# A residual stack of four conditioned layers: a second slot for the rounded W0, and another order of the operations and first loads

## The chip, the cores and the metric

The kernel runs on one core of a Trainium2 chip. Its engines are TensorE (PE, with PEld for its weight loads), VectorE (DVE), ScalarE (ACT), GpSimd (POOL) and SyncE (SP), which issues nearly all transfers. The metric is the device time of one execution in microseconds; lower is better.

## The reference

There are 128 samples of 128 tokens by 512 features, in fp32. Each sample has its own subject (of 8), category (of 64), language (of 9) and delta_t. Cut to what matters:

```
x = x + (x @ W0[subject]^T + b0[subject])                      # layer 0
x = x + rotate(x, amplitudes ** delta_t, frequencies * delta_t)  # layer 1, pairs of tokens
x = x + (x @ W2[category] + b2[category])                      # layer 2
h = relu(x @ W1[language] + b1[language])                       # layer 3
y = x + h @ Wup[language] + bup[language]
x = x + normalise(y) * gamma[language] + beta[language]
```

## The kernel before, in words

The program sorts the samples by subject, so that W0 (1 MB) is loaded once per subject: for the first sample and at seven later ones, called switches here. For each sample it loads x (256 KB, transposed), W2 (1 MB), W1 (256 KB) and a row of biases that is spread over the partitions.

Products with 512 columns are made in a split form: a value is rounded to fp32r (`_hi`) and what is left is kept too (`_lo`). Three groups of four matmuls are then summed: hi by hi, lo by hi, hi by lo. GpSimd first adds the identity to the diagonal of W0 and W2 (`fold_w0`, `fold_w2`), so that the residual comes with the product. ScalarE makes the `_hi` of the weights, x and x2T; VectorE makes the `_lo` of W0, W2 and x2T, GpSimd that of x and h.

One step of the loop over the sorted samples s has on TensorE: the first part of layer 0 for sample s + 1 (`l0_front`), layer 2 for s (`l2`), the rest of layer 0 for s + 1 (`l0_back`), the transposes of x3 (`transpose_x3`), the second product of layer 3 for s - 1 (`up`), the rotation of s + 1 (`rotate`) and the first product of layer 3 for s (`down`). On VectorE a step makes x2T_lo and w2_lo (`rest_of_x2T`, `rest_of_w2`), `mix` for the next rotation, and then: `centre` for s - 2 in place in PSUM, `finish_l2` (x3), `finish_norm` for s - 2 (the output tile yb), `finish_l0` (x1 of s + 1) and `add_x3` for s - 1, whose sum of the row ScalarE and GpSimd wait for. GpSimd's `add_beta` (x3 plus a row of the beta table, two inputs in SBUF) is released by `add_x3`. VectorE's w2_lo has both inputs in SBUF too; x1, x3, centre, norm, add_x3 and x2T_lo read one of theirs from PSUM.

The order on each engine is the order of the code. Waits are semaphores. An engine's sequencer works through its instructions in order, register loads from the table `ids` (TENSOR_LOAD and the register instructions behind it, printed as ISA) among them. SyncE has one queue: a transfer that waits holds back those behind it. Before, W0 has one rounded copy, so that ScalarE's rounding of the next subject's W0 waits for the last layer 0 of the previous one (`l0_done`, `x1_made`), and VectorE's w0_lo (`rest_of_w0`) ends a step.

Of the kernel before, what the change touches and what calls it, by code (L numbers as in the profile page):

```python
# [4 lines left out]
fp32 = mybir.dt.float32  # L5
# [13 lines left out]
def conditioned_residual_stack(  # L19
# [29 lines left out]
    PERIOD, AHEAD = 12, 4  # L49

    ctx = ExitStack()
    with ctx:
# [20 lines left out]
        ids = sb("ids", [1, 6 * B], i32)  # L73
# [6 lines left out]
        b0_in = sb("b0_in", [P, D])  # L80
        w0_hi = sb("w0_hi", [P, WD], fp32r)
        w0_lo = sb("w0_lo", [P, WD], fp32r)
        b0_sb = sb("b0_sb", [P, D])
# [57 lines left out]
        bias_sum = b2_in[1]  # L141

# [11 lines left out]
        beta_made = sem("beta_made")  # L154
        beta_stored = sem("beta_stored")
# [31 lines left out]
        b0_made = sem("b0_made")  # L187
# [41 lines left out]

        def is_first(eng, s):  # L230
            return eng.value_load(ids[0:1, bass.ds(4 * B + s, 1)], min_val=0, max_val=1)  # L231

# [3 lines left out]
        def diagonal_of(tile):  # L236

            return bass.AP(tile[:, :].tensor, 0, [[WD, P], [D + P, C], [1, P]])

# [8 lines left out]
        def _(sp):  # L248
# [5 lines left out]
            sp.sem_inc(b0_made, 1)  # L254
# [9 lines left out]
            def fetch_w0(sub):  # L264
                sp.dma_start(w0_in[:, :], W0T[bass.ds(sub, 1)].rearrange("o p c d -> p (o c d)")).then_inc(w0_loaded, 16)
                sp.dma_start(b0_in[:, :], b0[bass.ds(sub, 1)].rearrange("o d -> (o d)").partition_broadcast(P))\
                    .then_inc(w0_loaded, 16)
# [24 lines left out]
            def load_b2(s, k, j):  # L292

                sample = sample_of(sp, s) if k > 0 else 0
# [23 lines left out]
            fetch_w0(sp.value_load(irows[0:1, B:B + 1], min_val=0, max_val=S - 1))  # L318
# [9 lines left out]
            sp.wait_ge(ids_made, 2)  # L328
            load_x(1, 1, 1)
            sp.dma_start(wup_sb[:, :], Wup.rearrange("p l d -> p (l d)")).then_inc(wup_loaded, 16)  # L330
            load_w2(1, 1, 1)
            load_x(2, 2, 2)
            sp.wait_ge(bias_stored, 16)
            load_b2(0, 0, 0)
            load_b2(1, 1, 1)
            load_w1(1, 1, 1)
            load_w2(2, 2, 2)
            load_w0(1)
            load_x(3, 3, 3)
            load_w0(2)  # L340
            load_w0(3)
            sp.wait_ge(beta_made, 1)
            sp.dma_start(beta_rows, beta_in[0:L, :]).then_inc(beta_stored, 16)
# [694 lines left out]
```

## Time and profile before

| | us |
|---|---|
| median of 3 runs | 1192.44 |
| lowest, highest | 1184.87, 1194.69 |
| the profiled execution | 1197.32 |
| its span, first to last instruction | 1195.5 |

The profile page gives busy time by engine, TensorE's granted clock as a share of 2.4 GHz, the chain of work that ended last and the costliest groups of instructions. In the rows "[3.98 <-DMA b_in<-b]" means that the engine was idle for 3.98 us before the first instruction of the row, and what released it. Names are the program's without their numbers: w_in is w0_in or w2_in, ps_l is ps_l0 or ps_l2, x is any of x1 and x3. L741 is w2_lo, L724 w0_lo, L446 add_beta, L928 the matmuls of layer 2 that need w2_lo, L896 those of layer 0 that need w0_lo, L938 the transposes.

### The profile page before, as it was taken

What the parts mean: (1) busy time and instruction counts of PE and PEld (TensorE: products, weight loads), DVE (VectorE), ACT (ScalarE), POOL (GpSimd) and SP (SyncE); (2) the same over time, 40 slices, a digit from 0 to 9 for tenths busy, and PEclk for the clock granted to TensorE, in tenths of its full rate; (3) what the DMA queues carried; (4) which work ended last, traced back from release to release, by engine and by line L of the source; (5) the groups of instructions that cost most, each with busy time, mean ns of one, the idle gap of its engine ahead of it and who ended that gap; (6) DMA issues with size and microseconds to landing.
All of it is one profiled execution on the core that took longest, in us unless ns stands there. A gap on an engine that the chain in (4) does not pass through costs nothing.

```text
span 1195.5 us, 29696 instructions
## 1 busy us (share of the span) xinstructions
PE 1127.0 (94%) x6040; PEld 941.5 (79%) x6040; DVE 916.2 (77%) x1345; ACT 799.7 (67%) x1828; POOL 771.7 (65%) x793
## 2 busy tenths in 40 slices
PE   4879999999899999899998899999999999999996
PEld 2668878888788878788887788878887888788884
DVE  5757777877778787778787777777877778778786
ACT  3646666777677766667776676766676677667774
POOL 6256676666666676666675666766766666666664
PEclk8879999999899999999999899999998999989999
DMA  7777786878777778767768776788678677868772
GB/s 257 280 281 231 230 276 188 260 237 269 241 240 247 234 229 275 260 215 251 243 225 274 244 245 218 245 279 246 223 232 292 222 235 253 277 219 252 243 253 79
DMA packets 96847, 289.90 MB, mean 242 GB/s; under 512 B 11406, under 2 KB 12046, under 8 KB 78828
## 3 DMA queue, kind: packets, MB, share of 16 engines
q1 hardware_dynamic: 95756, 287.22, 73.7%
q14 instruction: 175, 1.43, 0.4%
q8 instruction: 52, 0.85, 0.3%
q10 hardware_dynamic: 864, 0.40, 0.1%
HBM read 253.74 MB, written 33.84 MB: 241 GB/s over the span
## 4 chain that ended last, share of the span: by engine, by line
PE 41%; SPq 34%; issue 15%; DMA 5%; DVE 2%; POOL 1%; ACT 1%; ACTq 0%; DVEq 0%; POOLq 0%
SPq L219 7%; PE ps_l L879 5%; PE ps_hT L948 5%; SPq L231 5%; PE ps_l L918 4%; PE ps_l L928 4%; PE ps_l L922 4%; PE ps_mix L907 4%; PE ps_l L896 4%; SPq L222 3%; SPq L234 3%; DMA b_in<-b 3%; SPq L225 2%; SPq L228 2%; PE ps_l L883 2%
## 5 line engine op out<-in xcount | busy, mean ns | idle before, releaser
L741 DVE TENSOR_TENSOR w_lo<-w_in,w_hi 128x1024 fp32r<-128x1024 f32 x256 | 313.4, 1265 | 0.0
L446 POOL TENSOR_TENSOR x<-x,beta_sb 128x512 f32<-128x512 f32 x128 | 175.2, 1369 | 165.8 <-DVE ps_y L776 150.1
L533 ACT ACTIVATE w_hi<-w_in 128x1024 fp32r<-128x1024 f32 x256 | 255.8, 1046 | 15.6 <-PE ps_l L922 14.9
L578 ACT ACTIVATE x3T<-ps_x3T,minus_bup 128x128 f32<-128x128 f32 x512 | 146.5, 368 | 84.1 <-PE ps_x3T L938 84.0
L416 POOL TENSOR_TENSOR w_in<-w_in,ident 128x512 f32<-128x512 f32 x128 | 164.6, 1286 | 54.8 <-DMA w_in<-W 54.6
L756 DVE TENSOR_TENSOR x2T_lo<-ps_mix,x2T_hi 128x512 fp32r<-128x512 f32 x128 | 88.4, 691 | 116.6 <-ACT x2T_hi L540 116.6
L422 POOL TENSOR_TENSOR x_lo<-x_in,x_hi 128x512 fp32r<-128x512 f32 x128 | 165.9, 1296 | 7.0 <-ACT x_hi L505 4.7
L879 PE MATMUL ps_l<-w_hi,x_hi 128*128 128x512 f32 x512 | 157.6, 432 | 6.3 <-issue 5.8
L433 POOL TENSOR_TENSOR rstd<-var_eps,minus_half 128x1 f32<-128x1 f32 x128 | 147.5, 1153 | 18.9 <-POOL var_eps L428 0.2
L907 PEld LDWEIGHTS ps_mix<-mix,x 128*128 128x128 f32 x1024 | 126.6, 194 | 34.3 <-issue 34.3
L948 PE MATMUL ps_hT<-x3T,w_in 128*128 128x128 f32 x1024 | 141.9, 284 | 10.9 <-ACT x3T L578 10.9
L907 PE MATMUL ps_mix<-mix,x 128*128 128x128 f32 x1024 | 144.3, 285 | 5.5 <-DVE x L749 5.5
L928 PE MATMUL ps_l<-w_lo,x2T_hi 128*128 128x512 f32 x512 | 139.7, 392 | 4.8 <-DVE w_lo L741 4.7
L763 DVE TENSOR_TENSOR x<-ps_l,b_in 128x512 f32<-128x512 f32 x128 | 88.5, 691 | 68.1 <-PE ps_l L928 68.0
L948 PEld LDWEIGHTS ps_hT<-x3T,w_in 128*128 128x128 f32 x1024 | 130.0, 199 | 12.8 <-issue 12.8
L918 PE MATMUL ps_l<-w_hi,x2T_hi 128*128 128x512 f32 x512 | 139.7, 395 | 0.0
L896 PE MATMUL ps_l<-w_lo,x_hi 128*128 128x512 f32 x512 | 138.2, 392 | 0.0
L922 PE MATMUL ps_l<-w_hi,x2T_lo 128*128 128x512 f32 x512 | 137.0, 389 | 0.0
L428 POOL TENSOR_SCALAR var_eps<-square_sum 128x1 f32<-128x1 f32 x128 | 46.8, 366 | 138.2 <-ACT squares L565 137.0
L498 ACT ACTIVATE ps_diag<-ident,cos 128x128 f32<-128x128 f32 x128 | 47.7, 372 | 125.8 <-DVE mix L718 125.3
L776 DVE SCALAR_TENSOR_TENSOR ps_y<-ps_y,x 128x512 f32<-128x512 f32 x128 | 89.5, 699 | 45.5 <-PE ps_y L961 45.5
L928 PEld LDWEIGHTS ps_l<-w_lo,x2T_hi 128*128 128x128 f32 x512 | 95.0, 188 | 28.6 <-DVE w_lo L741 9.7
(108 smaller groups left out, 1917.5 us busy)
## 6 DMA issues: line engine op xcount, KB each, us to landing
w_in<-W SPq DMA_DIRECT2D x128, 1024.0 KB, 6.3
x_in<-xT SPq DMA_DIRECT2D x128, 256.0 KB, 4.8
w_in<-W SPq DMA_DIRECT2D x128, 256.0 KB, 2.7
b_in<-bias_rows SPq DMA_DIRECT2D x128, 256.0 KB, 5.8
out<-yb SPq DMA_DIRECT2D x128, 256.0 KB, 5.3
w_in<-W0T SPq DMA_DIRECT2D x8, 1024.0 KB, 5.0
wup_sb<-Wup SPq DMA_DIRECT2D x1, 2560.0 KB, 9.4
gamma_sb<-gamma SPq DMA_DIRECT2D x1, 2560.0 KB, 9.9
```

The source lines that it names most:

```text
L416: pool.tensor_tensor(diagonal_of(w2_in[s % WB]), diagonal_of(w2_in[s % WB]), ident[:, :].unsqueeze(1).broadcast_to([P, C, P]), ALU.add).th ...
L422: pool.tensor_tensor(x_lo[s % 2][:, :], x_in[s % XB][:, :], x_hi[s % 2][:, :].bitcast(fp32), ALU.subtract).then_inc(x_lo_made, 1)
L446: pool.tensor_tensor(x3[s % X3B][:, :], x3[s % X3B][:, :], beta_sb[:, bass.ds(lang * D, D)], ALU.add)\
L533: act.activation(w2_hi[:, halves[n]], w2_in[s % WB][:, halves[n]], ACT.Copy).then_inc(w2_hi_made, 1)
L741: dve.tensor_tensor(w2_lo[:, half], w2_in[s % WB][:, half], w2_hi[:, half].bitcast(fp32), ALU.subtract).then_inc(w2_lo_made, 1)
L879: pe.matmul(ps_l0[:, :], x_hi[s % 2][:, c * N:(c + 1) * N], w0_hi[:, c * D:(c + 1) * D], start=(c == 0), stop=False)
L896: mm = pe.matmul(ps_l0[:, :], x_hi[s % 2][:, c * N:(c + 1) * N], w0_lo[:, c * D:(c + 1) * D], start=False, stop=(c == C - 1))
L907: mm = pe.matmul(ps_mix[:, c * N:(c + 1) * N], x1[:, c * P:(c + 1) * P], mix[:, :], start=True, stop=True)
L918: pe.matmul(ps_l2[:, :], x2T_hi[:, c * N:(c + 1) * N], w2_hi[:, c * D:(c + 1) * D], start=(c == 0), stop=False)
L922: mm = pe.matmul(ps_l2[:, :], x2T_lo[:, c * N:(c + 1) * N], w2_hi[:, c * D:(c + 1) * D], start=False, stop=False)
L928: mm = pe.matmul(ps_l2[:, :], x2T_hi[:, c * N:(c + 1) * N], w2_lo[:, c * D:(c + 1) * D], start=False, stop=(c == C - 1))
L948: mm = pe.matmul(ps_hT[:, :], w1_in[s % 2][:, c * A:(c + 1) * A], x3T[:, c * N:(c + 1) * N], start=(c == 0), stop=(c == C - 1))
```

## The change

- w0_hi and b0 have two slots, which the subjects use in turn; b0 is loaded straight into its slot and ScalarE's copy of it goes. ScalarE rounds the next W0 in front of w2_hi and no longer waits for layer 0; VectorE makes w0_lo right after w2_lo, in the step before its use. w0_lo itself keeps one slot, and TensorE waits for mix (behind w0_lo on VectorE) before the matmuls that read it.
- SyncE asks for W0 five steps ahead instead of four and before the output's store; two of its three register loads for W0 are made at switches alone. GpSimd's fold of W0 moves ahead of add_beta.
- VectorE's order within a step is new: w2_lo's first half before x2T_lo, x3 and x1 in front of centre, norm right behind centre.
- TensorE's columns of w0_hi come from a register, which adds a register load per step; the load for the language moves from ahead of layer 0 to behind layer 2. ScalarE makes the diagonal for mix after w2_hi.
- At the start x_lo of sample 0 and beta minus bup move to VectorE, two of the five parts of W_up's rest move to GpSimd, and W_up, gamma and beta are asked for earlier. The first sample's bias no longer goes through DRAM.

```diff
-            def rest_of_w0(s, first):
-
-                with dve.If(first):
-                    ordinal = ordinal_of(dve, s)
-                    dve.wait_ge(l0_done, s)
-                    split_w0(0, ordinal)
-                    split_w0(1, ordinal)
+            def rest_of_w0(s, first):
+
+                with dve.If(first):
+                    ordinal, slot = ordinal_of(dve, s), slot_of(dve, s)
+                    split_w0(0, ordinal, slot)
+                    split_w0(1, ordinal, slot)
...
                 with act.If(first):
-                    ordinal = ordinal_of(act, s)
+                    ordinal, slot = ordinal_of(act, s), slot_of(act, s)
                     act.wait_ge(w0_folded, ordinal)
-                    act.wait_ge(l0_done, s)
-                    act.wait_ge(x1_made, s)
-                    convert_w0()
+                    convert_w0(slot)
...
             for s in range(B):
+                rest_of_w2(s, 0)
                 rest_of_x2T(s)
-                rest_of_w2(s, 0)
+                first, slot = (is_first(dve, s + 1), slot_of(dve, s + 1)) if s < LAST else (None, None)
                 rest_of_w2(s, 1)
                 if s < LAST:
+                    rest_of_w0(s + 1, first)
                     make_mix(s + 1)
                 if s == 0:
-                    for n in range(3):
-                        rest_of_wup(n)
-                first = is_first(dve, s + 2) if s < LAST - 1 else None
+                    rest_of_wup(1)
+                finish_l2(s)
+                if s < LAST:
+                    finish_l0(s + 1, slot)
+                if s == 0:
+                    rest_of_wup(2)
                 if s == 2:
                     dve.wait_ge(gamma_loaded, 16)
                 if s >= 2:
                     centre(s - 2)
-                finish_l2(s)
-                if s >= 2:
                     finish_norm(s - 2)
-                if s < LAST:
-                    finish_l0(s + 1)
...
                 if s >= 1:
                     add_x3(s - 1)
-                if s < LAST - 1:
-                    rest_of_w0(s + 2, first)
...
             def load_w0(s):
 
-                first, sub, ordinal = is_first(sp, s), subject_of(sp, s), ordinal_of(sp, s)
+                first = is_first(sp, s)
                 with sp.If(first):
+                    sub, ordinal, slot = subject_of(sp, s), ordinal_of(sp, s), slot_of(sp, s)
                     sp.wait_ge(w0_lo_made, 2 * ordinal)
-                    sp.wait_ge(b0_made, ordinal)
-                    fetch_w0(sub)
+                    fetch_w0(sub, slot)
...
+                if k < LAST - 3:
+                    load_x(s + 4, k + 4, j + 4)
+                if k < LAST - 4:
+                    load_w0(s + 5)
                 if k >= 2:
                     store_out(s - 2, j - 2)
-                if k < LAST - 3:
-                    load_x(s + 4, k + 4, j + 4)
-                    load_w0(s + 4)
...
             for s in range(B):
-                lang_before = language_of(pe, s - 1) if s >= 1 else None
                 if s < LAST:
-                    l0_front(s + 1)
+                    l0_front(s + 1, slot)
                 l2(s)
+                here = language_offset(pe, s - 1) if s >= 1 else None
                 if s < LAST:
-                    l0_back(s + 1)
+                    l0_back(s + 1, slot)
+                if s < LAST - 1:
+                    slot = slot_of(pe, s + 2)
                 transpose_x3(s)
```

How this changes the rows of an engine, at the two places that matter below. VectorE in one step, from mix to add_x3 before (mix, then the flag of W0 and the language, centre, x3, norm, x1, add_x3):

```order
L718 SCALAR_TENSOR_TENSOR mix<-signed_swap,sin,ps_diag 128x128
L231 TENSOR_LOAD ids
L231 ISA x2
L228 TENSOR_LOAD ids
L228 ISA x2
L784 ISA
L784 SCALAR_TENSOR_TENSOR ps_y<-ps_y,neg_mean,gamma_sb 128x512
L763 TENSOR_TENSOR x_1<-ps_l,b_in 128x512
L795 SCALAR_TENSOR_TENSOR yb<-ps_y,rstd,x_3 128x512
L749 TENSOR_TENSOR x<-ps_l,b_sb 128x512
L776 SCALAR_TENSOR_TENSOR ps_y,y_sum<-ps_y,x_0 128x512
```

And with the change, from mix to x2T_lo of the next step (mix, x3, x1, the language's offset, centre, norm, add_x3, the first half of w2_lo, x2T_lo):

```order
L755 SCALAR_TENSOR_TENSOR mix<-signed_swap,sin,ps_diag 128x128
L802 TENSOR_TENSOR x_1<-ps_l,b_in 128x512
L785 ISA
L785 TENSOR_TENSOR x<-ps_l,b_sb 128x512
L232 TENSOR_LOAD ids
L232 ISA x2
L823 ISA
L823 SCALAR_TENSOR_TENSOR ps_y<-ps_y,neg_mean,gamma_sb 128x512
L834 SCALAR_TENSOR_TENSOR yb<-ps_y,rstd,x_3 128x512
L815 SCALAR_TENSOR_TENSOR ps_y,y_sum<-ps_y,x_0 128x512
L777 TENSOR_TENSOR w_lo<-w_in,w_hi 128x1024
L792 TENSOR_TENSOR x2T_lo<-ps_mix,x2T_hi 128x512
```

Centre stands behind x1 and a register load, norm follows centre at once, and w2_lo follows add_x3 at once; x1 has got a register instruction of its own.

TensorE from the last matmuls of layer 2 to the first of `up`, before:

```order
L928 MATMUL ps_l<-w_lo,x2T_hi 128x512 x4
L890 MATMUL ps_l<-w_hi,x_lo 128x512 x2
L896 MATMUL ps_l<-w_lo,x_hi 128x512 x4
L938 MATMUL ps_x3T<-ident,x_0 128x128 x4
L958 ISA
```

With the change:

```order
L962 MATMUL ps_l<-w_lo,x2T_hi 128x512 x4
L232 TENSOR_LOAD ids
L232 ISA x2
L922 MATMUL ps_l<-w_hi,x_lo 128x512 x2
L930 MATMUL ps_l<-w_lo,x_hi 128x512 x4
L238 TENSOR_LOAD ids
L238 ISA x2
L972 MATMUL ps_x3T<-ident,x_2 128x128 x4
L992 ISA
```

The language's register load stands between layer 2 and the rest of layer 0, and that of the slot between layer 0 and the transposes. Before, the one load stood ahead of layer 0's first matmuls.

## Rows read from the trace of the kernel before

**Rows 1.** Page, part 1: busy time of each engine.

```profile
PE 1127.0 (94%) x6040; PEld 941.5 (79%) x6040; DVE 916.2 (77%) x1345; ACT 799.7 (67%) x1828; POOL 771.7 (65%) x793
```

**Rows 2.** Busy time in four stretches, columns in the first line.

```profile
core 0: us, PE busy (x) PEld busy (x) DVE busy (x) ACT busy (x) POOL busy (x), PEclk, DMA share, GB/s
...
59.96:78.41 18.45, 12.33 (x47) 9.96 (x48) 6.99 (x11) 6.05 (x14) 10.12 (x12) 0.63 0.83 314
...
298.10:313.30 15.20, 11.62 (x49) 9.25 (x47) 10.99 (x13) 8.51 (x18) 11.69 (x12) 0.78 0.71 247
313.30:414.55 101.25, 101.25 (x565) 86.01 (x564) 80.38 (x121) 71.86 (x169) 68.20 (x71) 1.00 0.74 237
...
476.82:491.27 14.45, 10.76 (x48) 8.62 (x47) 10.33 (x13) 8.80 (x18) 11.15 (x12) 0.88 0.85 289
```

**Rows 3.** TensorE's timeline: start us, us, instruction, idle before and releaser.

```profile
78.41 0.60 PE L938 MATMUL ps_x3T<-ident,x 128*128 128x128 f32 x4
...
1182.56 0.63 PE L938 MATMUL ps_x3T<-ident,x 128*128 128x128 f32 x4 [0.94 <-DVE x L763]
```

**Rows 4.** Timeline at the switch at 480 us; last, the waits.

```profile
476.42 1.29 POOL L410 TENSOR_TENSOR w_in<-w_in,ident 128x512 f32<-128x512 f32 x1 [3.98 <-DMA b_in<-b]
...
480.28 2.00 ACT L509 ACTIVATE w_hi<-w_in 128x1024 fp32r<-128x1024 f32 x2 [3.02 <-DVE x L749]
...
POOL x L446 <- issue: 15.5, 1, 15.5
```

**Rows 5.** VectorE's timeline in an undisturbed step.

```profile
571.82 2.35 DVE L741 TENSOR_TENSOR w_lo<-w_in,w_hi 128x1024 fp32r<-128x1024 f32 x2
574.09 0.34 DVE L718 SCALAR_TENSOR_TENSOR mix<-signed_swap,sin,ps_diag 128x128 f32<-128x128 f32 x1
```

**Rows 6.** Timeline of the step at 427 us, three engines.

```profile
427.29 3.45 DVE L741 TENSOR_TENSOR w_lo<-w_in,w_hi 128x1024 fp32r<-128x1024 f32 x2
...
427.36 2.30 POOL L446 TENSOR_TENSOR x<-x,beta_sb 128x512 f32<-128x512 f32 x1
...
423.64 0.60 PE L938 MATMUL ps_x3T<-ident,x 128*128 128x128 f32 x4
...
429.80 0.61 PE L928 MATMUL ps_l<-w_lo,x2T_hi 128*128 128x512 f32 x2
430.79 0.73 PE L928 MATMUL ps_l<-w_lo,x2T_hi 128*128 128x512 f32 x2 [0.38 <-DVE w_lo L741]
...
431.82 1.08 PE L896 MATMUL ps_l<-w_lo,x_hi 128*128 128x512 f32 x4
432.74 0.60 PE L938 MATMUL ps_x3T<-ident,x 128*128 128x128 f32 x4
```

**Rows 7.** SyncE: a register load, duration ns min/median/max, first and last start.

```profile
L222 SPq TENSOR_LOAD <-ids x127: 261/264/1058, 34.6 to 1155.9; - x127
```

**Rows 8.** The language's register load, columns as in rows 7.

```profile
L228 PEldq TENSOR_LOAD <-ids x128: 295/303/1134, 41.5 to 1184.6; - x128
...
L228 DVEq TENSOR_LOAD <-ids x128: 297/306/1094, 57.7 to 1188.3; - x128
L228 DVEq FUSED_REGOPS  x128: 183/183/183, 58.1 to 1188.6; - x128
```

**Rows 9.** VectorE's timeline at the end.

```profile
1187.12 0.76 DVE L784 SCALAR_TENSOR_TENSOR ps_y<-ps_y,neg_mean,gamma_sb 128x512 f32<-128x512 f32 x1 [2.46 <-ACT squares L565]
1188.09 0.75 DVE L795 SCALAR_TENSOR_TENSOR yb<-ps_y,rstd,x 128x512 f32<-128x512 f32 x1 [0.20 <-POOL rstd L433]
1188.76 0.69 DVE L776 SCALAR_TENSOR_TENSOR ps_y<-ps_y,x 128x512 f32<-128x512 f32 x1
1189.36 0.14 DVE L776 DVE_READ_ACCUMULATOR ps_y<-ps_y,x 128x1 f32 x1
```

**Rows 10.** The load in 482 to 485 us, and ScalarE's timeline there.

```profile
L228 PEldq TENSOR_LOAD <-ids x1: 306/306/306, 483.9 to 483.9; - x1
...
482.71 1.12 ACT L578 ACTIVATE x3T<-ps_x3T,minus_bup 128x128 f32<-128x128 f32 x4
```

More of the change, by code:

```diff
@@ L349, in step @@
                     load_b2(s + 2, k + 2, j + 2)
+                if k < LAST - 3:
+                    load_x(s + 4, k + 4, j + 4)
+                if k < LAST - 4:
+                    load_w0(s + 5)
                 if k >= 2:
                     store_out(s - 2, j - 2)
[L352 to L354 removed]
                 if k < LAST - 1:
                     load_w1(s + 2, k + 2, j + 2)
[L358 to L362 removed]
+            for s in range(HEAD):
                 step(s, s, s)
[L364 removed]
+            with nc.Fori(HEAD, B - TAIL - PERIOD + 1, PERIOD, engines=[sp.engine]) as i:
                 for j in range(PERIOD):
[L366 to L367 removed]
+                    step(i + j, PERIOD, HEAD + j)
+            for s in range(B - TAIL, B):
                 step(s, s, s)
@@ L473, in _ @@
                     fold_w2(s + 2)
+                if s < LAST - 2:
+                    fold_w0(s + 3)
+                if s == 0:
+                    for n in range(3, len(wup_parts)):
+                        rest_of_wup(n)
                 if s == 1:
@@ L505, in round_x, with convert_w0 @@
                 act.activation(x_hi[s % 2][:, :], x_in[s % XB][:, :], ACT.Copy).then_inc(x_hi_made, 1)
-            def convert_w0():
-                for n, half in enumerate(halves):
-                    act.activation(w0_hi[:, half], w0_in[:, half], ACT.Copy).then_inc(w0_hi_made[n], 1)
-                act.activation(b0_sb[:, :], b0_in[:, :], ACT.Copy).then_inc(b0_made, 1)
+            def convert_w0(slot):
+                for n in range(2):
+                    act.activation(w0_hi[:, half_of(slot, n)], w0_in[:, halves[n]], ACT.Copy)\
+                        .then_inc(w0_hi_made[n], 1)
             def round_w0(s):
@@ L621, in _ @@
                     round_x(s + 2)
-                    make_diag(s + 2)
+                    round_w0(s + 2)
                 if s == 0:
-                    for n in range(2, len(wup_parts)):
+                    for n in range(3, len(wup_parts)):
                         round_wup(n)
@@ L748, in finish_l0 @@
                 dve.wait_ge(l0_done, s + 1)
[L749 removed]
+                dve.tensor_tensor(x1[:, :], ps_l0[:, :], b0_sb[:, bass.ds(slot * D, D)], ALU.add).then_inc(x1_made, 1)
             def rest_of_x2T(s):
@@ L950, in down, with up @@
                 mm.then_inc(hT_done, 1)
-            def up(s, lang):
-                y, here = ps_y[s % 2], bass.ds(lang * D, D)
+            def up(s, offset):
+                y, here = ps_y[s % 2], bass.ds(offset, D)
                 if s >= 2:
```

179 lines of the change are left out of this document (99 added, 80 removed).

## The prediction

> **What bounds the kernel now.** I read the page, then stretches with their granted clock, then one step on every engine. TensorE is busy 94% of the span [rows 1]. Twelve steps without a disturbance take 101.25 us, and TensorE is busy in all of it, at the full 2.4 GHz [rows 2]: 8.44 us a step, with no gap. The other 116 us or so lie elsewhere. The fourth transposes (sample 3) begin at 78.41 us, the last at 1182.56 [rows 3]; these 124 steps take 1104.2 us where 124 x 8.44 is 1046.6. So 58 us are lost inside the loop and the start lasts 78.4 us.
>
> I take the start of each sample's transposes as the step's mark, T. Seven steps, where the weights of a new subject come in, last 12.6 to 16.4 us; together they lose 42 us. The one shown lasts 14.45 us with TensorE at 88% clock [rows 2]. Its chain: GpSimd waits 3.98 us for W0 (the transfer was issued one step earlier), and ScalarE waits 3.02 us for x1, made from the last matmuls that read the only rounded W0 [rows 4]; x3T and TensorE's next matmuls are queued behind that rounding. The remaining 16 us are some 30 steps of 8.6 to 9.1 us, whose cause matters below.
>
> **The change, part by part.**
>
> *Subject switches.* The second slot takes away ScalarE's wait; the W0 transfer is issued about a step earlier, so GpSimd's wait goes too. ScalarE still needs 2.0 us for the two halves (the 0.61 us copy of b0 goes), in front of w2_hi. It has idle time there, so I cost it at nothing. VectorE's two w0_lo now stand between w2_lo and mix, and TensorE gets a new wait for mix before the last four matmuls of layer 0. w0_lo twice, at the price of w2_lo twice, and mix end 2.6 us after w2_lo (571.82 to 574.43 [rows 5]); the matmuls that need them follow w2_lo by 1.0 us [rows 6], or 1.3 with what comes below. So 1.3 us are lost per switch if GpSimd keeps out, 2.4 if one of its instructions gets between; I take 1.9 (bounds 1.0 and 3.0): 13 us instead of 42.
>
> *Start.* GpSimd waited 15.5 us for the beta table [rows 4], and the step up to 78.41 took 18.45 us, at 63% clock [rows 2]. Gamma and beta are now asked for before the steps' loads, and W_up before sample 1. Some 15 MB lie ahead of beta's end on the queue; at the 314 GB/s of that stretch [rows 2] beta lands near 50 us, before its first use. I put the mark of sample 3 at 67 us (bounds 63 and 75).
>
> *SyncE.* Two register loads per step leave its queue (0.26 us each for the load alone [rows 7], and its arithmetic), so W2 is asked for earlier. This removes late W2 as a reason for slow steps, worth at most those 16 us.
>
> *The new order on VectorE.* This term decides. Before, a step ran x1, add_x3, a wait for x2T_hi, x2T_lo, w2_lo twice in 2.35 us, mix, centre, x3, norm [rows 5]. add_beta on GpSimd (L446) is released by add_x3 and was done before w2_lo began. Now x1 is followed by centre, norm, add_x3 and at once w2_lo: add_beta is released exactly as w2_lo starts. What then happens is in the trace: w2_lo began at 427.29, add_beta at 427.36, the pair of w2_lo took 3.45 us instead of 2.35, add_beta 2.30, and TensorE restarted L928 at 430.79 [rows 6]. These two instructions shut each other out, one whole instruction at a time. x2T_lo between them reads PSUM and doesn't free anything.
>
> So the loop closes like this, from the end of layer 0's matmuls to the next end:
> - wait and address of x1: 0.18 us (0.11 before; x1 now computes its address after the wait)
> - x1 to centre: 0.76. The register load for gamma's offset stands behind x1's wait, so it can't run ahead: 0.306 + 0.183 [rows 8], and some 0.27 for the assertion, the gaps and centre's own address instruction. x1's own 0.61 is covered by it
> - centre to norm: 0.96; norm to add_x3: 0.67; add_x3 to its end: 0.74 [rows 9]. In the order before, x3 lay between centre and norm and hid that wait
> - w2_lo, add_beta, w2_lo: 3.45; to TensorE 0.05
> - from the third L928 to the end of L896: 2.11 (430.79 to 431.82 + 1.08) [rows 6].
>
> Sum 8.92 us (8.84 to 8.98), against 8.44. The same sum for the order before with add_beta in the way gives the slow steps it had: 423.64 to 432.74 is 9.10 [rows 6].
>
> *The register load on TensorE.* Before, it stood in front of layer 0's first matmuls, behind eight queued ones. Now one load stands between the last L928 and the next matmul (and one more before the transposes). When TensorE has just waited at the third L928, its queue is empty: two matmuls (0.34 + 0.23 us) cover a load that takes 0.303 us [rows 8] and, with its arithmetic and gaps as on VectorE, 0.64 to 0.80 until the next matmul. I take 0.28 us exposed, including the slower restart of the matmul behind a gap (bounds 0 and 0.40). That gives 9.2 us a step. That the load doesn't pass a wait is read from the trace: at 483 us it started at 483.9, when the last piece of x3T was ready (482.71 + 1.12) [rows 10].
>
> The Trainium skill, "TensorE: Matmul & The Clock Gate", section "Architectural detail: the array is 16× 32×32, not 1× 128×128", gives TensorE a queue of 64 instructions with a window that pulls weight loads ahead. If waits sat in that queue, the load would be hidden and the step would be 8.92 us; the trace speaks against it with the 483.9 above.
>
> **Sum.** 67 + 117 x 9.2 + 7 x (9.2 + 1.9) - 0.7 (the last step has no layer 0) + 12.9 from the last mark to the end of the span + 1.8 around the span = 1235 us. The profiled execution of before took 1197.3 (span 1195.5), the median is 1192.4. Against the first the terms are: start -11, switches -29, slow steps -16, new steady step +94 (124 x 0.76). I add nothing for before's 4.9 us over its median, since it comes from disturbances that this sum replaces: 1235.
>
> **Rivals.**
> 1. *The register load is hidden, VectorE's chain still closes the loop*: 8.92 us a step. For it: the load needs only 0.3 us. Against it: the 483.9 [rows 10]. 1235 - 124 x 0.28 = 1200 us: no change.
> 2. *The other side: TensorE stays the bound.* Without a wait the third L928 begins 6.61 us after T (429.80 + 0.45 - 423.64 [rows 6]), so w2_lo's second half has until 6.56. My chain ends at 6.92 (0.16 to the end of L896, then 0.18 + 0.76 + 0.96 + 0.67 + 0.74 + 3.45): 0.36 us decides. TensorE would never wait if GpSimd came to add_beta only after w2_lo (then the pair takes 2.35), or if centre's register load ran ahead. 67 + 117 x 8.46 + 7 x 10.4 + 14 = 1144 us (1135 to 1165). For it: VectorE is busy 77%, and both W0 and W2 arrive earlier. Against it: the pair with add_beta between at 427.29, and an order that asks for add_beta there in every step.
> 3. *The clock falls at the switches.* A gap of 1.9 us comes on top of 0.7 us of waits per step. The switches shown had a mean clock of 0.88 over 14.45 us and 0.78 over 15.20 [rows 2]: 3.5 and 6.7 us at 1.2 instead of 2.4 GHz, which cost half of that. Seven times 1.7 to 3.4 us is 12 to 24 more: 1247 to 1259, and up to 1290 if it falls in other steps too.
> 4. *The change doesn't do what it says*: W0's rounding could still be late. GpSimd's fold and the transfer have more than a step now, so I give it nothing of its own.
>
> The Trainium skill, "SBUF — State Buffer", section "Who interferes with whom", says that an instruction without a second SBUF input never meets GpSimd. By it x1, centre and norm can't be slowed, and the whole loss must show in w2_lo and w0_lo.
>
> **Chances and numbers.** 1235 (1215 to 1250): 0.50. Rival 1 (1188 to 1210): 0.18. Rival 2: 0.20. Rival 3 (1247 to 1290): 0.10. Others 0.02. A measurement can tell about 1% here, so the bounds are 1180.5 and 1204.4 us. Faster: rival 2 and a little of rival 1, 0.22. Same: most of rival 1, 0.16. Slower 0.62. The range leaves out two thirds of rival 2 and half of rival 3: 1155 to 1255.
>
> **What would show it.** Transposes 9.1 to 9.3 us apart at full clock; the w2_lo pair stretched with add_beta at 2.3 us in nearly every step; TensorE waiting for w2_lo before the third matmul of that group over 100 times, and an "issue" gap behind the fourth. And for the rest: no GpSimd wait on W0, no ScalarE wait on x1, seven switches under 12 us, beta's wait gone. Steps at 8.5 us would say that the chain from x1 to w2_lo is shorter than I made it; 8.9 that the register load is covered.

## The result, and the profile after

The changed kernel takes 1219.57 us (median of 4 runs, 1218.49 to 1222.91) against 1192.12 us (4 runs, 1184.87 to 1194.69). The ratio is 1.024, 95% interval 1.0213 to 1.0267: slower by about 27 us. The profiled execution took 1222.91 us, with a span of 1221.1.

The marks, the starts of a sample's transposes (now L972), for samples 3 and 127 in TensorE's timeline of the changed kernel. These answer to [rows 3].

```profile
72.37 0.38 PE L972 MATMUL ps_x3T<-ident,x 128*128 128x128 f32 x2
...
1208.12 0.41 PE L972 MATMUL ps_x3T<-ident,x 128*128 128x128 f32 x2 [0.94 <-DVE x L802]
```

The start got 6 us shorter, the 124 steps take 1135.8 us instead of 1104.2. Twelve undisturbed steps and the second step, busy time in stretches (columns: stretch, length, then PE, PEld, DVE, ACT, POOL busy with instructions, granted clock, DMA share, GB/s), against [rows 2]:

```profile
40.77:54.70 13.93, 11.08 (x44) 8.74 (x45) 9.87 (x7) 5.31 (x12) 9.08 (x6) 0.75 1.00 404
...
321.44:429.97 108.53, 108.53 (x566) 83.51 (x564) 85.62 (x120) 71.69 (x169) 78.37 (x73) 1.00 0.71 234
```

That is 9.04 us a step at full clock where it was 8.44. The "busy" of a stretch is of no help here: TensorE counts as busy in all of it, before and after. What tells is the busy time of its weight loads (PEld), 83.51 of 108.53 now, 86.01 of 101.25 in [rows 2], and the list of waits. From the waits of the changed kernel (engine, tile, line, releaser: us in total, times, longest):

```profile
POOL x L471 <- DVE ps_y L815: 292.9, 128, 4.8
...
DVE x L785 <- PE ps_l L930: 128.4, 127, 1.9
...
PEld ps_l L962 <- DVE w_lo L777: 49.4, 126, 0.4
...
PEld ps_l L922 <- issue: 46.3, 124, 1.2
...
PEld ps_l L930 <- DVE mix L755: 11.1, 7, 1.6
```

TensorE waits for w2_lo 126 times and then, right behind, has an "issue" gap 124 times. At the seven switches it waits for mix. ScalarE's wait for x1 and GpSimd's wait for W0 in the steps, and GpSimd's 15.5 us for beta [rows 4], are gone. The two groups that collide, on the page (mean ns of one behind the comma):

```profile
L471 POOL TENSOR_TENSOR x<-x,beta_sb 128x512 f32<-128x512 f32 x128 | 254.0, 1984 | 292.9 <-DVE ps_y L815 292.9
L777 DVE TENSOR_TENSOR w_lo<-w_in,w_hi 128x1024 fp32r<-128x1024 f32 x256 | 379.0, 1480 | 0.6 <-issue 0.6
```

Before, the means were 1369 and 1265 ns. One step in the timeline (start us, us, instruction, idle before and releaser):

```profile
577.23 0.60 PE L972 MATMUL ps_x3T<-ident,x 128*128 128x128 f32 x4
...
577.61 0.69 DVE L785 TENSOR_TENSOR x<-ps_l,b_sb 128x512 f32<-128x512 f32 x1 [0.98 <-PE ps_l L930]
...
578.38 0.76 DVE L823 SCALAR_TENSOR_TENSOR ps_y<-ps_y,neg_mean,gamma_sb 128x512 f32<-128x512 f32 x1
...
579.34 0.75 DVE L834 SCALAR_TENSOR_TENSOR yb<-ps_y,rstd,x 128x512 f32<-128x512 f32 x1 [0.20 <-DVE ps_y L823]
...
580.00 0.69 DVE L815 SCALAR_TENSOR_TENSOR ps_y<-ps_y,x 128x512 f32<-128x512 f32 x1
...
580.61 1.22 DVE L777 TENSOR_TENSOR w_lo<-w_in,w_hi 128x1024 fp32r<-128x1024 f32 x1
...
580.99 2.00 POOL L471 TENSOR_TENSOR x<-x,beta_sb 128x512 f32<-128x512 f32 x1 [2.27 <-DVE ps_y L815]
...
581.75 0.68 DVE L792 TENSOR_TENSOR x2T_lo<-ps_mix,x2T_hi 128x512 fp32r<-128x512 f32 x1
...
582.35 1.73 DVE L777 TENSOR_TENSOR w_lo<-w_in,w_hi 128x1024 fp32r<-128x1024 f32 x1
...
584.12 0.30 PEld L962 LDWEIGHTS ps_l<-w_lo,x2T_hi 128*128 128x128 f32 x2 [0.37 <-DVE w_lo L777]
...
584.79 0.30 PEld L922 LDWEIGHTS ps_l<-w_hi,x_lo 128*128 128x128 f32 x2 [0.37 <-issue]
584.80 0.72 PE L922 MATMUL ps_l<-w_hi,x_lo 128*128 x2
...
585.36 1.09 PE L930 MATMUL ps_l<-w_lo,x_hi 128*128 128x512 f32 x4
586.29 0.38 PE L972 MATMUL ps_x3T<-ident,x 128*128 128x128 f32 x2
```

And TensorE's register load for the language in this step (instruction, times: ns min/median/max, first and last start):

```profile
L232 PEldq TENSOR_LOAD <-ids x1: 295/295/295, 584.1 to 584.1; - x1
```

Read it as a loop: x1, centre, norm, add_x3, the first w2_lo, add_beta on GpSimd with x2T_lo on VectorE beside it, the second w2_lo, TensorE's third matmul of L962, the last of L930, the next x1. Nothing in it is idle by choice. From the end of the first w2_lo (581.83) add_beta runs 1.16 us by itself, and the second w2_lo ends 1.1 us later than two in a row would. Part of that is x2T_lo, which now stands between the two: with add_beta cut to one column (below) the pair still takes 2.95 us (580.86 to 583.81) and not 2.35, so add_beta adds 0.52 and x2T_lo 0.60 us.

By marks, and with what a switch loses counted over the kernel's own steady step, the sum before and after is: start -6; seven switches, 42.3 us lost before and 10.3 now, -32; other slow steps -10; the steady step 124 x 0.59 = +73. Together +25, which is the difference of the spans (25.6).

### The profile page after: what moved, and what is told of

Its sections match the earlier page's. It is cut to its first block, busy times and chain, and to the rows that moved or that the text cites. A ratio compares the mean times of both kernels' runs of the same rounds, so it can differ in the third digit from the quotient of the medians.

```text
span 1221.1 us, 30478 instructions
## 1 busy us (share of the span) xinstructions
PE 1175.1 (96%) x6040; PEld 897.6 (74%) x6040; DVE 952.9 (78%) x1345; ACT 789.2 (65%) x1820; POOL 872.5 (71%) x794
## 4 chain that ended last, share of the span: by engine, by line
PE 88%; DVE 4%; issue 3%; DMA 2%; DVEq 2%; ACT 1%; SPq 0%; POOL 0%; POOLq 0%; ACTq 0%
PE ps_l L962 11%; PE ps_mix L941 10%; PE ps_l L930 10%; PE ps_l L956 9%; PE ps_l L912 9%; PE ps_l L952 8%; PE ps_hT L982 8%; PE ps_l L922 6%; PE ps_x3T L972 4%; PE ps_l L916 4%; PE ps_y L995 2%; PE ps_y L993 2%; PE ps_y L992 2%; DVE w_lo L761 1%; DMA x_in<-xT 1%
## 5 line engine op out<-in xcount | busy, mean ns | idle before, releaser
L471 POOL TENSOR_TENSOR x<-x,beta_sb 128x512 f32<-128x512 f32 x128 | 254.0, 1984 | 292.9 <-DVE ps_y L815 292.9
L777 DVE TENSOR_TENSOR w_lo<-w_in,w_hi 128x1024 fp32r<-128x1024 f32 x256 | 379.0, 1480 | 0.6 <-issue 0.6
L785 DVE TENSOR_TENSOR x<-ps_l,b_sb 128x512 f32<-128x512 f32 x128 | 88.5, 692 | 128.4 <-PE ps_l L930 128.4
L962 PE MATMUL ps_l<-w_lo,x2T_hi 128*128 128x512 f32 x512 | 169.0, 421 | 0.0
L912 PE MATMUL ps_l<-w_hi,x_hi 128*128 (+1 forms) x512 | 152.0, 419 | 4.8 <-issue 2.6
L930 PE MATMUL ps_l<-w_lo,x_hi 128*128 128x512 f32 x512 | 140.5, 396 | 9.1 <-DVE mix L755 8.1
L447 POOL TENSOR_SCALAR var_eps<-square_sum 128x1 f32<-128x1 f32 x128 | 132.5, 1035 | 11.4 <-ACT squares L592 0.7
L962 PEld LDWEIGHTS ps_l<-w_lo,x2T_hi 128*128 128x128 f32 x512 | 86.9, 189 | 60.7 <-DVE w_lo L777 49.4
L930 PEld LDWEIGHTS ps_l<-w_lo,x_hi 128*128 128x128 f32 x512 | 96.1, 189 | 34.5 <-DVE mix L755 11.1
L834 DVE SCALAR_TENSOR_TENSOR yb<-ps_y,rstd,x 128x512 f32<-128x512 f32 x128 | 96.1, 751 | 26.7 <-DVE ps_y L823 25.6
L567 ACT ACTIVATE x2T_hi<-ps_mix 128x512 fp32r<-128x512 f32 x128 | 76.4, 597 | 62.4 <-PE ps_mix L941 62.3
## 6 DMA issues: line engine op xcount, KB each, us to landing
gamma_sb<-gamma SPq DMA_DIRECT2D x1, 2560.0 KB, 11.1
```

What stands on the lines that cost most here:

```text
L471: pool.tensor_tensor(x3[s % X3B][:, :], x3[s % X3B][:, :], beta_sb[:, bass.ds(here, D)], ALU.add)\
L777: dve.tensor_tensor(w2_lo[:, half], w2_in[s % WB][:, half], w2_hi[:, half].bitcast(fp32), ALU.subtract).then_inc(w2_lo_made, 1)
L912: pe.matmul(ps_l0[:, :], x_hi[s % 2][:, c * N:(c + 1) * N], w0_hi[:, columns_of(slot, c)], start=(c == 0), stop=False)
L930: mm = pe.matmul(ps_l0[:, :], x_hi[s % 2][:, c * N:(c + 1) * N], w0_lo[:, c * D:(c + 1) * D], start=False, stop=(c == C - 1))
L962: mm = pe.matmul(ps_l2[:, :], x2T_hi[:, c * N:(c + 1) * N], w2_lo[:, c * D:(c + 1) * D], start=False, stop=(c == C - 1))
```

## Experiments

The theory was that VectorE's new order makes the loss, plus an exposed register load on TensorE. The rival was that the loss is all on TensorE's side. The first four kernels below ran together (the kernel before took 1196.7 us beside them). So did both edits together, the late W0, SyncE's order and W_up with both edits (1196.6), the two forms of x1 (1198.5), and the last two, SyncE's order with the load behind layer 2 and W_up in the changed kernel (1199.8). Ratios compare better than times.

**VectorE's order of before, in the changed kernel**

```diff
-                rest_of_w2(s, 0)
                 rest_of_x2T(s)
+                rest_of_w2(s, 0)
...
-                finish_l2(s)
-                if s < LAST:
-                    finish_l0(s + 1, slot)
...
                     centre(s - 2)
+                finish_l2(s)
+                if s >= 2:
                     finish_norm(s - 2)
+                if s < LAST:
+                    finish_l0(s + 1, slot)
...
```

> The changed kernel with VectorE's order within a step put back to that of the kernel before (x2T_lo, w2_lo twice, w0_lo, mix, centre, x3, norm, x1, add_x3); everything else stays changed. Theory T (the loss comes from VectorE's new order, which makes add_beta start together with w2_lo in every step): the w2_lo pair takes 2.35 us again, TensorE doesn't wait for it, steps of 8.44 to 8.50 us, switches 1 to 2 us over that; with the changed kernel's start (mark of sample 3 at 72.4 us) 72.4 + 117 x 8.47 + 7 x 9.9 + 13 = 1145 us (1138 to 1160), ratio to before 0.96. Rival R (the loss comes from TensorE's own stream, the register load that now stands behind layer 2): steps stay near 9.0 us, about 1210 us or more.

Measured: 1162.33 us (4 runs), ratio 0.9734 (0.9701 to 0.9767). add_beta and w2_lo in one step of this kernel:

```profile
590.81 1.27 POOL L471 TENSOR_TENSOR x<-x,beta_sb 128x512 f32<-128x512 f32 x1 [1.50 <-DVE ps_y L815]
...
592.24 2.35 DVE L777 TENSOR_TENSOR w_lo<-w_in,w_hi 128x1024 fp32r<-128x1024 f32 x2
```

Eight undisturbed steps of this kernel:

```profile
477.07:545.46 68.39, 68.39 (x377) 57.37 (x376) 53.66 (x81) 47.68 (x114) 46.19 (x49) 1.00 0.75 247
```

8.55 us. The rival is out. Putting the order back gives 57 us, more than the whole loss of 27: everything else in the change together is a gain. The order is three moves (w2_lo before x2T_lo, x3 and x1 before centre, norm behind centre), and no run made them one by one. But 17 us of the expected gain are missing: 0.1 us in each step, and switches that came to 10.4 to 11.1 us instead of 9.9.

**TensorE's register load back in front of layer 0**

```diff
+                here = language_offset(pe, s - 1) if s >= 1 else None
                 l0_front(s + 1, slot)
                 l2(s)
-                here = language_offset(pe, s - 1) if s >= 1 else None
                 l0_back(s + 1, slot)
```

> The changed kernel with TensorE's register load of the language offset moved from behind layer 2 to in front of layer 0's first matmuls, as in the kernel before. Theory T: only the exposed 0.22 us (the time from w2_lo's end to the next transposes is 2.17 us in the changed kernel where it was 1.95 before) goes, since VectorE's loop still closes at 8.8: step 9.03 to 8.82, at least 0.1 us less; 12 to 26 us less than the changed kernel, 1195 to 1208 us, ratio to before 1.00 to 1.01. Rival R: it gives all of the loss back, steps of 8.44 us and about 1147 us. If the load was hidden all along: no change, 1220 us.

Measured: 1193.89 us (10 runs), ratio 0.9984 (0.9965 to 1.0002). Twelve steps:

```profile
311.39:417.57 106.18, 106.18 (x566) 84.75 (x565) 85.61 (x120) 71.67 (x170) 78.18 (x73) 1.00 0.73 239
```

8.85 us: the load's place costs 0.18 us a step, 22 us of the 27; another 4 us are at the start (mark of sample 3 at 68.35, not 72.37), whose cause stays open. The list of waits has no "issue" gap at L922 any more, while the wait for w2_lo stays (47.0 us in 120 times). With this one line moved, the change is neither faster nor slower than before.

**Only VectorE's new order, in the kernel before**

The same lines the other way round, in the kernel before.

> The kernel before with one thing of the change: VectorE's new order within a step (x1, centre, norm, add_x3, w2_lo, x2T_lo, w2_lo, mix, x3). TensorE keeps its register loads where they were. Theory T: the loop x1, centre, norm, add_x3, w2_lo, add_beta, w2_lo closes at 8.75 to 8.85 us with the pair of w2_lo at 3.45; start 78.4 and seven switches with some 40 us as before: 78.4 + 124 x 8.8 + 40 + 14.7 = 1224 us (1212 to 1235), slower than before by 2 to 3%. Rival R: the order costs nothing while TensorE's stream is the old one, so the time is that of the kernel before, 1192 us.

Measured: 1208.37 us (4 runs), ratio 1.0125 (1.0086 to 1.0164). The order alone is slower, by some 12 us. The median step is 8.75 us, as expected, the time 4 us under the range: the seven switches lost 24 us here, not 40, though W0 is asked for and rounded as in the kernel before. One row was not expected, centre on VectorE in this kernel:

```profile
255.77 0.76 DVE L784 SCALAR_TENSOR_TENSOR ps_y<-ps_y,neg_mean,gamma_sb 128x512 f32<-128x512 f32 x1
...
264.87 0.76 DVE L784 SCALAR_TENSOR_TENSOR ps_y<-ps_y,neg_mean,gamma_sb 128x512 f32<-128x512 f32 x1 [0.43 <-issue]
```

In nearly every fourth step (30 in all) centre starts 0.35 us late though its address is ready and nothing holds it in the semaphores; those steps last 9.1 us. The other kernels with this order don't have this pattern. Its cause stays open.

**add_beta cut to one column**

```diff
-                pool.tensor_tensor(x3[s % X3B][:, :], x3[s % X3B][:, :], beta_sb[:, bass.ds(here, D)], ALU.add)
+                pool.tensor_tensor(x3[s % X3B][:, 0:1], x3[s % X3B][:, 0:1], beta_sb[:, bass.ds(here, 1)], ALU.add)
```

> The changed kernel with add_beta on GpSimd cut to one of its 512 columns per sample; it leaves out the addition of beta to the other 511 columns. Order, waits and register loads are those of the changed kernel. Theory T: with nothing long to collide with, the pair of w2_lo takes 2.4 us, VectorE's loop closes at about 7.8 us and TensorE is the bound again: steps of 8.44 to 8.5 us, about 1147 us. Rival R (register load and TensorE's stream): steps stay above 8.9. A third possibility: add_x3 and centre's address chain alone keep VectorE late, steps between 8.5 and 8.9.

Measured: 1169.99 us (one run), and in its timeline:

```profile
580.86 1.22 DVE L777 TENSOR_TENSOR w_lo<-w_in,w_hi 128x1024 fp32r<-128x1024 f32 x1
581.24 0.89 POOL L471 TENSOR_TENSOR x<-x,beta_sb 128x1 f32<-128x1 f32 x1 [2.70 <-DVE ps_y L815]
...
582.59 1.22 DVE L777 TENSOR_TENSOR w_lo<-w_in,w_hi 128x1024 fp32r<-128x1024 f32 x1
```

Only two waits for w2_lo are left (0.6 us), and the step falls from 9.03 to 8.62 us, so the collision is worth 0.41 us with the load where it is. This row also shows the lock best: an addition of a single column takes 0.89 us because it ends 0.05 us after the first w2_lo (582.08). The 8.44 was not reached. It isn't the load: the "issue" gap at L922 is down from 124 steps to 13 (3.4 us). What is left is 0.11 us a step at x1, found with the next run, and TensorE's waits for x2T_lo, 12.8 us in 34 steps.

**Both edits together**

> Both edits in one kernel: the changed kernel with VectorE's order of before and with TensorE's register load of the language offset in front of layer 0's first matmuls. With VectorE's old order alone the steps were 8.54 to 8.56 us, 0.11 more than the 8.44 of the kernel before; with the load alone in front, a step fell from 9.03 to 8.85. Theory T: the 0.11 is what the load behind layer 2 exposes where TensorE's queue isn't empty, so steps of 8.44 us, 1162.3 - 124 x 0.11 = 1149 us (1144 to 1155), ratio to before about 0.96. Rival: the 0.11 belongs to the other new register load (the slot) or to the order itself: steps stay at 8.55, 1162 us.

Measured: 1162.88 us (6 runs), ratio 0.9723 (0.9698 to 0.9749), and 8.56 us a step. The theory for the 0.11 us fell: with VectorE's old order the load's place is worth nothing. TensorE waits for w2_lo only 6 times with that order, in either place of the load, and with the load behind layer 2 (the first experiment) the "issue" gap at L922 comes 12 times, not 124; that its queue still holds work there is inferred from this. The 0.11 is in the timeline. First the kernel before, then this kernel:

```profile
575.69 1.07 PE L896 MATMUL ps_l<-w_lo,x_hi 128*128 128x512 f32 x4
...
576.87 0.69 DVE L749 TENSOR_TENSOR x<-ps_l,b_sb 128x512 f32<-128x512 f32 x1
...
577.74 0.98 PE L907 MATMUL ps_mix<-mix,x 128*128 128x128 f32 x7
```

```profile
569.56 1.07 PE L931 MATMUL ps_l<-w_lo,x_hi 128*128 128x512 f32 x4
...
570.85 0.69 DVE L785 TENSOR_TENSOR x<-ps_l,b_sb 128x512 f32<-128x512 f32 x1
...
571.69 1.02 PE L942 MATMUL ps_mix<-mix,x 128*128 128x128 f32 x7
```

x1 starts 0.11 us after layer 0's last matmul in the one, 0.22 in the other, since VectorE computes the slot's address only after the wait. Rotation (ps_mix) starts 0.15 to 0.18 us after x1's end in both. So TensorE waits for x1 in every step; the runs below show it for this kernel, and the same gap speaks for it before the change too. The profile puts this gap down to "issue", and a busy share of 100% hides it.

**x1 without an address behind the wait**

```diff
-                dve.wait_ge(l0_done, s + 1)
-                dve.tensor_tensor(x1[:, :], ps_l0[:, :], b0_sb[:, bass.ds(slot * D, D)], ALU.add).then_inc(x1_made, 1)
+                def add_b0(n):
+                    ...
+                    dve.wait_ge(l0_done, s + 1)
+                    dve.tensor_tensor(x1[:, :], ps_l0[:, :], b0_sb[:, n * D:(n + 1) * D], ALU.add).then_inc(x1_made, 1)
...
+                with dve.If(slot):
+                    add_b0(1)
+                with dve.If(1 - slot):
+                    add_b0(0)
```

> As the kernel with both edits, but x1 on VectorE is written twice, once for each slot of b0, under a branch on the slot that runs ahead of the wait, so that no address is computed between the wait for layer 0's last matmul and x1. In the kernel with both edits x1 starts 0.22 us after that matmul's end and the first matmul that reads x1 0.15 us after x1's end, the step is 8.55 to 8.56; in the kernel before x1 starts 0.107 us after it and the step is 8.44. Theory: x1 lies on the loop of TensorE (layer 0's end, x1, rotation), so the 0.11 us of address come straight out of each step: 8.44 us, 1162.9 - 124 x 0.11 = 1149 us (1146 to 1154). Rival: the matmul waits for nothing and the 0.11 is TensorE's own (the slot's addresses in its queue): 1162 us. A branch that stalls VectorE would show as more than 1163.

Measured: 1151.81 us (5 runs), ratio 0.9615 (0.9595 to 0.9634). Eight steps:

```profile
473.01:540.55 67.54, 67.54 (x377) 57.35 (x376) 53.65 (x81) 47.67 (x114) 46.20 (x49) 1.00 0.74 250
```

8.44 us again, and x1 starts 0.11 us behind layer 0's last matmul. Of the kernels here that compute the whole result it is the fastest, 47 us faster than the kernel before on the same chip.

**x1 with a fixed b0**

```diff
+        b0_first = sb("b0_first", [P, D])
...
-                dve.tensor_tensor(x1[:, :], ps_l0[:, :], b0_sb[:, bass.ds(slot * D, D)], ALU.add).then_inc(x1_made, 1)
+                dve.tensor_tensor(x1[:, :], ps_l0[:, :], b0_first[:, :], ALU.add).then_inc(x1_made, 1)
```

> As the kernel with both edits, but x1 adds a fixed copy of the first subject's b0 for every sample, with no address to compute; it leaves out the other subjects' b0. The same theory as for the branch: steps of 8.44 us and about 1149 us, without a branch. If the branch has a price of its own, this run is faster than the one with the branch.

Measured: 1149.22 us (one run), median step 8.44. With no address and no branch the 0.11 us is gone just the same, so it belongs to the address. The branch has no price in the steady step; whether it costs 1 or 2 us elsewhere can't be told from one run.

**W0 rounded as late as before**

```diff
                 if s < LAST - 1:
                     round_x(s + 2)
-                    round_w0(s + 2)
...
                     make_diag(s + 2)
+                    round_w0(s + 2)
...
                     act.wait_ge(w0_folded, ordinal)
+                    act.wait_ge(l0_done, s)
+                    act.wait_ge(x1_made, s)
```

> As the kernel with both edits, but W0 is rounded as late as before: ScalarE's rounding stands behind that of W2 again and waits for the last matmuls of layer 0 and for x1 (the second slot stays, so nothing needs these waits). Theory: the seven switches go from some 10.4 back to 12 to 15 us as in the kernel before (42 us lost there in seven), so 1149 + 7 x (5 - 2) = 1170 us (1160 to 1180). Rival: the earlier transfer and the clock did the work and the rounding is hidden anyway: below 1155 us.

Measured: 1170.34 us (4 runs), ratio 0.9785 (0.9752 to 0.9818). Against both edits together (1162.88, same chip) that is 7.5 us, where I expected some 20. The switches took 12.1 to 12.6 us (10.4 to 12.5 with both edits alone), not the 12.6 to 16.4 of before. So the late rounding made only a quarter of the 32 us that the change gained at switches. How the rest divides isn't shown. The earlier transfer and w0_lo's new place were not tried by themselves, and VectorE's order alone, with W0 as before, had already taken the loss from 42 to 24 us. The clock goes with it: in the kernel before, the granted clock fell in stretches that include the switches (0.78 and 0.88 in [rows 2]); in the kernel with the order alone one switch is touched (half clock, 1.2 GHz, from 304.7 to 308.2 us), and in the changed kernel it is 1.00 (2.4 GHz) from 54.6 to 1215.2 us.

**SyncE's order of before**

```diff
+                if k >= 2:
+                    store_out(s - 2, j - 2)
                 if k < LAST - 3:
                     load_x(s + 4, k + 4, j + 4)
                 if k < LAST - 4:
                     load_w0(s + 5)
-                if k >= 2:
-                    store_out(s - 2, j - 2)
```

> As the kernel with both edits, but in each step SyncE waits for and stores the output before it asks for x and W0, as in the kernel before. Theory A (the some 30 steps of 8.6 to 9.1 us in the kernel before came from transfers asked for late): such steps come back, up to 16 us more, 1150 to 1165. Theory B (they came from the disturbance that each switch left behind, add_beta falling onto w2_lo for some steps after it): no difference, 1149 us.

Measured: 1180.12 us (4 runs), ratio 0.9866 (0.9831 to 0.9901): 17 us lost by the order on a queue that only issues transfers. Neither theory holds. The waits for transfers are few (the longest sum is ScalarE's for x, 9.4 us in 4 times, 7.1 with both edits alone), and the pair of w2_lo keeps its 2.35 us. In the waits TensorE has "issue" in front of layer 0 in 42 steps (15.8 us), just where its register load stands. That load in this kernel, then with both edits (instruction, times: ns min/median/max):

```profile
L232 PEldq TENSOR_LOAD <-ids x128: 295/479/1139, 40.2 to 1166.3; - x128
```

```profile
L232 PEldq TENSOR_LOAD <-ids x128: 296/301/592, 40.4 to 1149.5; - x128
```

The maximum in [rows 8], 1134 ns, was the same thing in the kernel before. Two of its steps, the marks and SyncE's issue of the output's store:

```profile
131.16 0.60 PE L938 MATMUL ps_x3T<-ident,x 128*128 128x128 f32 x4
132.02 0.35 SPq L312 DMA_DIRECT2D out<-yb  x1
...
140.26 0.60 PE L938 MATMUL ps_x3T<-ident,x 128*128 128x128 f32 x4
...
355.50 0.60 PE L938 MATMUL ps_x3T<-ident,x 128*128 128x128 f32 x4
...
359.28 0.36 SPq L312 DMA_DIRECT2D out<-yb  x1
363.94 0.60 PE L938 MATMUL ps_x3T<-ident,x 128*128 128x128 f32 x4
```

And TensorE's load in each of the two:

```profile
L228 PEldq TENSOR_LOAD <-ids x1: 1134/1134/1134, 133.1 to 133.1; - x1
...
L228 PEldq TENSOR_LOAD <-ids x1: 301/301/301, 357.5 to 357.5; - x1
```

Where the store is issued a microsecond ahead of the load, the load takes 1.13 us and the step 9.10; where it isn't, 0.30 and 8.44. Counted over the 128 loads of the kernel before: 29 of the 35 that start within 1.45 us behind a store's issue take over 0.4 us, and 2 of the other 93. Of its 30 steps between 8.6 and 9.6 us outside the switches, 23 have such a load. In the kernel of this run it is 80 of 109, and 1 of the other 19.

**The same, with the register load behind layer 2**

The diff on SyncE's order just shown, on the kernel of the first experiment.

> VectorE's old order, SyncE's order of before (store first, then x and W0), but TensorE's register load left behind layer 2 as in the changed kernel. With the load in front, SyncE's old order cost 17 us: TensorE's load took 0.48 us in the median and over 0.4 us in most steps, together with ScalarE's and SyncE's loads at the same moment. Theory C (register loads of several engines that fall together make each other late): behind layer 2 the load meets none of them, steps are 8.55 again, 1162 to 1167 us. Theory A (SyncE's old order makes transfers late): some 17 us more than with the new order of SyncE, about 1180 us, wherever TensorE's load stands.

Measured: 1167.69 us (4 runs), ratio 0.9735 (0.9677 to 0.9792), median step 8.56. The cost of SyncE's order is gone when TensorE's load stands elsewhere; only 2 of its 128 loads take over 0.4 us. Theory A is out. Of theory C the half on place holds. That it is other engines' loads that make this one long does not: in this run 97 of TensorE's loads start beside one of GpSimd's with no store near, and all take 0.30 to 0.32 us. Nor is it only the issue of x, which follows the store in the slow steps: with both edits 101 loads start within 1.45 us behind that issue with no store near, and none takes over 0.4 us, while in the first experiment 10 of 18 near a store do with no issue of x near. It may add to it: with SyncE's old order and the load in front, 65 of 75 near a store are long where x is issued close by, 15 of 34 where it isn't. The loads of VectorE show the same as TensorE's (with both edits 81 of 191 over 0.4 us near a store's issue, 5 of 205 elsewhere). That the store is the cause rests on these counts; no run took the store away.

**All rests of W_up on VectorE**

In the diff the first loop is GpSimd's, the second place VectorE's.

```diff
-                if s == 0:
-                    for n in range(3, len(wup_parts)):
-                        rest_of_wup(n)
...
                 if s == 0:
-                    rest_of_wup(2)
+                    for n in range(2, len(wup_parts)):
+                        rest_of_wup(n)
```

> The changed kernel with the rests of W_up all made by VectorE, none by GpSimd. Theory: the changed kernel's second step (13.93 us) is long because GpSimd's two W_up rests (5.67 us) and VectorE's own and its w2_lo (3.41 and 3.39 us) shut each other out, and x2T_lo is queued behind w2_lo. Without them each takes 1.2 us: VectorE has 3 x 1.22 us of W_up, one w2_lo of 1.2 and x2T_lo until TensorE goes on, at about 46.8 us instead of 48.6: second step 11 to 12.5 us, the rest as in the changed kernel, 1217 to 1219 us. Rival: VectorE becomes later with two more instructions, no gain.

Its reason is in the second step of the changed kernel:

```profile
41.21 5.67 POOL L457 TENSOR_TENSOR wup_sb<-wup_sb,wup_hi 128x1024 fp32r<-128x1024 f32 x2
41.24 3.41 DVE L807 TENSOR_TENSOR wup_sb<-wup_sb,wup_hi 128x1024 fp32r<-128x1024 f32 x1
...
44.57 3.39 DVE L777 TENSOR_TENSOR w_lo<-w_in,w_hi 128x1024 fp32r<-128x1024 f32 x1
...
48.62 2.08 PE L956 MATMUL ps_l<-w_hi,x2T_lo 128*128 128x512 f32 x4 [2.81 <-DVE x2T_lo L792]
```

and in the same place of this run:

```profile
40.21 3.49 DVE L804 TENSOR_TENSOR wup_sb<-wup_sb,wup_hi 128x1024 fp32r<-128x1024 f32 x3
...
43.62 1.22 DVE L774 TENSOR_TENSOR w_lo<-w_in,w_hi 128x1024 fp32r<-128x1024 f32 x1
```

Measured: 1215.52 us (one run). The second step took 9.73 us instead of 13.93, and the mark of sample 3 is at 66.46 instead of 72.37. VectorE by itself is done with W_up at 43.70 us, the two engines together at 46.88.

With both edits, the same diff:

> As the kernel with both edits, but VectorE makes all five parts of W_up's rest; GpSimd makes none (two before). In the changed kernel these two on GpSimd (5.67 us for the pair) and VectorE's own of 3.41 and w2_lo of 3.39 us stretched each other in the second step, which took 13.93 us. Theory: without the collision VectorE needs two more instructions of 1.22 us and each of the others falls back to 1.2: 1 to 4 us less, 1146 us (1143 to 1149). Rival: the start is bound by transfers and the clock, no difference.

Measured: 1162.22 us (6 runs), ratio 0.9718 (0.9692 to 0.9744), against 1162.88 on the same chip: no difference. The second step fell from 10.36 to 8.84 us, but a later one (sample 3) took 10.22.

## Why the prediction came out as it did

The direction, the mechanism and the likeliest case (1215 to 1250 us) were right. The profiled execution took 12 us less than the 1235, the median 15. By the prediction's own steps:

- *The new order on VectorE closes the loop.* Right. x1 to centre 0.77 us (0.76 forecast), centre to norm 0.96 (0.96), norm to add_x3 0.66 (0.67), the w2_lo pair from its start to its end 3.47 (3.45). The chain was priced at 8.92; with the load hidden it is 8.85. The 0.07 is at the joint of add_x3 and w2_lo: w2_lo starts at 580.61 together with the reading of the accumulator, 0.61 us after add_x3, not 0.74. The exclusion by whole instructions is shown twice, by the run with one column and by W_up. x2T_lo, which reads one operand from PSUM, ran beside add_beta 126 times and kept 0.68 to 0.69 us, and x1 and centre kept 0.69 and 0.76 us beside GpSimd's other additions; norm met GpSimd in 7 steps only. With that the trace agrees with the Trainium skill, "SBUF — State Buffer", section "Who interferes with whom", by which a VectorE instruction with at most one input in SBUF, outside the modes that use two ports, doesn't contend with GpSimd. The order's price is 0.31 us of step (8.44 to 8.75 in the kernel before), 38 us over 124 steps, of which that kernel got two thirds back at switches and slow steps. In rival 2 the pair of w2_lo was taken at 2.35 us without add_beta; with x2T_lo between it is 2.95, which still leaves TensorE without a wait (6.42 against 6.56).
- *x1's wait and address.* The size was right (0.11 to 0.22 measured, 0.11 to 0.18 forecast), but I saw it only as a term of the new loop. The address costs 0.11 us in the old order as well, because TensorE waits for x1 there. With the order alone the step is 8.75, with the slot's addresses 8.85: so the 0.59 us of the changed step are 0.31 for the order, 0.10 for the address and 0.18 for the load. The 0.10 is put down to the address because x1 starts 0.22 us behind the matmul in the one kernel and 0.11 in the other; they differ in more than that. The one step of the working that failed is "TensorE is busy in all of it [...] with no gap": rival 2's 8.46 would have been 8.55, and its 1144 us some 11 more.
- *The register load on TensorE.* Right in kind: it starts at 584.1 only after the third L962 got w2_lo, and L922 follows with a gap. Mis-sized: 0.18 us (9.03 - 8.85), not 0.28. That is 12 us over 124 steps, and the chain's 0.07 another 9. With VectorE's old order the same load costs nothing (1162.88 us against 1162.33). The Trainium skill, "TensorE: Matmul & The Clock Gate", section "Architectural detail: the array is 16× 32×32, not 1× 128×128", has a queue of 64 instructions out of which weight loads can be pulled ahead of matmuls. It says nothing there of register loads, and the one behind a wait did not run ahead, by the 584.1 above.
- *Subject switches.* 1.43 us over a step (10.46), against 1.9 forecast: the two w0_lo took 2.35 us without GpSimd between them, the lower case. The gain was 32 us, forecast 29.
- *Start.* Mark at 72.4, forecast 67 (bounds 63 and 75). Beta's wait went as said. What I didn't price is the collision of W_up's rests; without it the mark was at 66.5.
- *Slow steps.* I gave the whole 16 us to late W2 and SyncE. The gain was 10 us, and SyncE's order does bear on it, but by another way: 23 of the 30 steps had a register load on TensorE of over 0.4 us, up to 1.13, behind a store's issue. They lost 10 of the 14 us. The step at 427 us shown in [rows 6] is of the rarer kind, with add_beta on w2_lo and a load of 0.30 us; whether late W2 is behind these few stays open (GpSimd waited for W2 49 times before, once now).
- *The clock.* It stayed at 2.4 GHz from 54.6 us to the last steps (rival 3 is out), with gaps of 0.37 us and 0.2 us in each step and 1.2 us at switches.

The errors add up: +5 for the start, -3 for the switches, +6 for the slow steps and -21 for 124 steps of 9.03 instead of 9.2 give, with rounding, the -12 of the profiled execution. The forecast of the time was in part luck: two of these errors, 11 us, stand against 24 us of the others.

## What to carry to other kernels

A bound engine that is "busy in all of it" may still wait: follow the loop through the other engines and look at the 0.1 us between a producer's end and the consumer's start, since an address computed behind a wait costs its full time in each step there. Put no register load and no address behind a wait on the loop; put them ahead of it, or branch ahead of it to instructions with fixed addresses. When an order is changed, look which instruction of another engine is released at its new neighbour's start, since two engines that exclude each other should be released one after the other.

## What the runs showed of the hardware

- VectorE and GpSimd exclude each other by whole instructions where both read two operands from SBUF (w2_lo or W_up's rest beside add_beta or W_up's rest): one column on GpSimd took 0.89 us beside w2_lo, W_up's rest took 3.41 us on VectorE beside GpSimd and 1.16 us (3.49 for three) alone.
- A register load from SBUF takes 0.30 us on TensorE, and up to 1.14 us when it starts about 1 us behind SyncE's issue of the output's store. In the kernel before, this went with 23 of the 30 slow steps (8.6 to 9.6 us where the others take 8.44).
- An address made of a register (one instruction of 0.06 us, with the gaps 0.11) stands behind the wait of its own instruction and isn't computed ahead of it.
- Two conditional branches ahead of a wait on VectorE cost nothing that the steady step shows (8.44 us).
